# A recommendation tower on one core: GpSimd folds before it gathers in a group's first duo

## Chip, cores and metric

One core of one Trainium2 chip runs the whole kernel. The metric is the device time of one execution in microseconds; lower is better. Time before: 1720.88 us, the median of three runs (1719.58 to 1720.91).

## What is computed

For 1024 examples, 32 embedding rows of 32 numbers are looked up by index. Then comes a compressed interaction network of two layers, and a small MLP over its pooled maps and 16 dense features:

```python
e = stack([tbl_f[ids[:, f]] for f in range(32)], axis=1)        # 1024 x 32 x 32
# _cin_forward(e, filters): x0 = prev = e, and for each of two filters W
z = einsum('bhd,bmd->bhmd', x0, prev).reshape(b, h * m, d)
cur = relu(einsum('bpd,pn->bnd', z, W[0]))                      # 128 maps; prev = cur
# result: both layers' maps, summed over d                      # 1024 x 256
h = concatenate([result, dense_ctx], axis=1)                    # 1024 x 272
h = relu(h @ W_top1 + b_top1)                                   # 512
h = relu(h @ W_top2 + b_top2)                                   # 256
y = h @ W_top3                                                  # 1024 x 1
```

Layer 2 has 32 x 128 products per example and column d and takes most of the work. All in float32.

## The kernel before, in words

**Tiling.** The batch is cut into 8 tiles of 128 examples, and each tile's 32 columns d into 8 groups of 4, so there are 64 groups (`GROUPS`). A group has four tiles j of 128 examples. Two of them are a duo, so a group has two duos, and the duos are numbered n = 0 to 127 throughout. The engines run their own programs and meet at semaphores. Each group has 8 steps (0 to 3 for the first duo, 4 to 7 for the second), each for TensorE, ScalarE and VectorE.

**Layer 2.** TensorE multiplies the maps by the second filter for a block of four fields (`fill`, three matmuls of 512 columns, L911 to L913, since values are split into a high and a low part). In a step it fills two banks for ScalarE and then two for VectorE, of a ring of six. ScalarE multiplies its bank by the fields (L596) and writes four slices of 128 into a region of the tile `scaled`; its four steps i = 0 to 3 in a duo write regions 2, 3, 1, 0 (`REGIONS`). VectorE multiplies and adds its banks into a chain at column 1024 (`UPPER`) of `scaled` (L767). TensorE's ScalarE banks are only two, so it waits for ScalarE's `fill_scaled` of the step before ahead of each fill.

**Folding on GpSimd.** For each duo n, four things add up what was scaled: `add_by_transfer` (L392) issues a DMA that adds most of the upper half of `scaled` to the lower; it waits for ScalarE to end the duo. `add_chain` (L400) adds the chain's 128 columns. `fold_levels` halves the rest: level 0 with 1024 columns and level 1 with 512 (both L411), and L417 into `total`; it waits for the transfer of its own duo. `pool_group` (L425, L427, L429, L433) ends a group. Folding runs one duo behind: after the transfer of duo n is issued, `fold_levels(n - 1)` folds the duo in front. All of GpSimd's counts on the duo go to one semaphore, `folded`: the chain's add is the first of four, the levels the second and third, L417 the fourth.

**Who waits for it.** ScalarE's `group` waits ahead of step i of a duo for the transfer of the same duo one group earlier (i = 0) and for `folded` (`FOLDED_FOR`): the chain's add for i = 0, level 0 for i = 2, all for i = 3.

**Gathers.** Each duo also issues two indirect DMAs that fetch embedding rows (L384). 48 are issued ahead of the loop, the other 208 in the duos n = 0 to 103. ScalarE asks for a batch tile's rows at the start of the group that lies two ahead of its first.

**The next group's layer 1.** Within a group VectorE makes the products of fields for the next group (L728), ScalarE rounds them (L558, L566), and after step 3 VectorE takes what rounding left, `take_rests` (L734): `rests` = `pairs` minus `rounded`, all three in SBUF, 2560 columns. It signals `rests_ready`. TensorE multiplies the rests in step 5 (L854) and the last of them in step 6 (L832); ScalarE takes the maps (L542), VectorE their low part after step 6 (L740), and with that TensorE's next group may start.

**The order around the change.** GpSimd's loop is written out by hand: in a first duo (n even) transfer, two gathers, a wait for the rests of the next group (`rests_ready` at n // 2 + 2; not in the last group), the fold of duo n - 1, the chain add of n, then `pool_group` of the group in front. In a second duo (n odd): transfer, fold, two gathers, chain add.

Of the kernel before, what the change touches and what calls it, by code (L numbers as in the profile page):

```python
# [32 lines left out]
GROUPS = BATCH_TILES * GROUPS_OF_BT  # L33
# [18 lines left out]
DUOS = TILES // 2  # L52
# [25 lines left out]
def positive(count):  # L78

    return not isinstance(count, int) or count > 0  # L80
# [17 lines left out]
def dlrm_tower(nc, dense, ids, tables, w_top1, b_top1, w_top2, b_top2, w_top3, filter0, filter1, out):  # L98
# [3 lines left out]
    with ExitStack() as ctx:  # L102
# [6 lines left out]
        def sem(name):  # L109
            return ctx.enter_context(nc.semaphore(name))  # L110
# [106 lines left out]
        rests_ready = sem("rests_ready")  # L217
# [76 lines left out]
        def layer1_through(n):  # L294

            return sum(layer == 1 for _, layer, _ in mlp_steps[:n + 1])

        def steps_through(half, layer):

            return max(n + 1 for n, (h, l, _) in enumerate(mlp_steps) if (h, l) == (half, layer))  # L300
# [70 lines left out]
        def _(pool):  # L371
# [6 lines left out]
            def gather(bt, f):  # L378
                if bt == 1 and f == 0:
                    pool.wait_ge(ids_loaded, 16)  # L380
                if bt and f == 0:

                    pool.wait_ge(rows_gathered, bt * (16 * FIELDS))
                pool.indirect_dma_start(embedded[:, f, bt * WIDTH:(bt + 1) * WIDTH], None, tables[f][:, :],  # L384
                                        bass.IndirectOffsetOnAxis(ap=ids_all[:, bt, f:f + 1], axis=0)
                                        ).then_inc(rows_gathered, 16)

            def add_by_transfer(n):

                tiles = scaled[:, n % DUOS, :, :]  # L390
                pool.wait_ge(fill_scaled, (n + 1) * (2 * S_FILLS))
                pool.dma_start(tiles[:, :, MAPS:UPPER], tiles[:, :, UPPER + MAPS:2 * UPPER],  # L392
                               accum_op=ALU.add).then_inc(transferred[n % DUOS], 16)

            def add_chain(n, width=MAPS):

                tiles = scaled[:, n % DUOS, :, :]
                pool.wait_ge(fill_scaled, (n + 1) * (2 * S_FILLS))
                pool.wait_ge(chain_added, (n + 1) * V_ADDS)
                nc.gpsimd.tensor_tensor(tiles[:, :, 0:width], tiles[:, :, 0:width], tiles[:, :, UPPER:UPPER + width],  # L400
                                        ALU.add).then_inc(folded, 1)

            def fold_levels(n):

                G, duo = n // DUOS, n % DUOS
                tiles = scaled[:, duo, :, :]
                if n < GROUPS * DUOS - 1:
                    pool.wait_ge(transferred[duo], (G + 1) * 16)
                for k, width in enumerate((COLS, 256)):
                    pool.wait_ge(folded, n * FOLDS + 1 + k)  # L410
                    nc.gpsimd.tensor_tensor(tiles[:, :, 0:width], tiles[:, :, 0:width], tiles[:, :, width:2 * width],  # L411
                                            ALU.add).then_inc(folded, 1)
                pool.wait_ge(folded, n * FOLDS + 3)
                if positive(G - 1):
                    pool.wait_ge(pooled1_added, G)
                here = total[:, G % 2, duo * 2 * MAPS:(duo + 1) * 2 * MAPS].rearrange("p (j n) -> p j n", j=2)
                nc.gpsimd.tensor_tensor(here, tiles[:, :, 0:MAPS], tiles[:, :, MAPS:2 * MAPS],  # L417
                                        ALU.add).then_inc(folded, 1)

            def pool_group(G):  # L420

                tile = total[:, G % 2, :]
                steps = G * POOLINGS
                pool.wait_ge(folded, (G + 1) * (DUOS * FOLDS))
                nc.gpsimd.tensor_scalar(out=tile, in0=tile, scalar1=0.0, scalar2=None, op0=ALU.max).then_inc(total_added, 1)  # L425
                pool.wait_ge(total_added, steps + 1)
                nc.gpsimd.tensor_tensor(tile[:, 0:HALF], tile[:, 0:HALF], tile[:, HALF:COLS], ALU.add).then_inc(total_added, 1)  # L427
                pool.wait_ge(total_added, steps + 2)
                nc.gpsimd.tensor_tensor(tile[:, 0:MAPS], tile[:, 0:MAPS], tile[:, MAPS:HALF], ALU.add).then_inc(total_added, 1)  # L429
                pool.wait_ge(total_added, steps + POOLINGS)  # L430
                pool.wait_ge(pooled1_added, G + 1)
                acc = pooled1[:, G // GROUPS_OF_BT * MAPS:(G // GROUPS_OF_BT + 1) * MAPS]
                nc.gpsimd.tensor_tensor(acc, tile[:, 0:MAPS], acc, ALU.add).then_inc(pooled1_added, 1)  # L433

            def fold_pooled(bt):

                wide = pooled0_wide[:, bt * COLS:(bt + 1) * COLS]
                pool.wait_ge(pooled0_added, (bt + 1) * GROUPS_OF_BT + 1)
                nc.gpsimd.tensor_tensor(wide[:, 0:HALF], wide[:, 0:HALF], wide[:, HALF:COLS],
                                        ALU.add).then_inc(pooled_folded, 1)  # L440
                pool.wait_ge(pooled_folded, 2 * bt + 1)
                nc.gpsimd.tensor_tensor(pooled0[:, bt, :], wide[:, 0:P], wide[:, P:2 * P],
                                        ALU.add).then_inc(pooled_folded, 1)
# [7 lines left out]
            for n in range(GROUPS * DUOS - 1):  # L451
                add_by_transfer(n)
                first = FIELDS + AHEAD + n * GATHERS
                if n % DUOS == 0:
                    for bt, f in rows[first:first + GATHERS]:
                        gather(bt, f)
                    if n < (GROUPS - 1) * DUOS:

                        pool.wait_ge(rests_ready, n // DUOS + 2)
                    if n:  # L460
                        fold_levels(n - 1)
                    add_chain(n)
                    if n:
                        pool_group(n // DUOS - 1)
                else:
                    fold_levels(n - 1)
                    if n % (GROUPS_OF_BT * DUOS) == GROUPS_OF_BT * DUOS - 1:
                        fold_pooled(n // (GROUPS_OF_BT * DUOS))
                    for bt, f in rows[first:first + GATHERS]:
                        gather(bt, f)  # L470
                    add_chain(n)
# [564 lines left out]
```

## Time and profile before

| | |
|---|---|
| median of three runs | 1720.88 us |
| the profiled execution | 1721.33 us |
| its span | 1719.6 us |
| TensorE matmul busy | 1678.3 us (98%) |
| VectorE busy | 1539.1 us (90%) |
| ScalarE busy | 1413.8 us (82%) |
| GpSimd busy | 1414.7 us (82%) |
| granted TensorE clock, mean | 0.999 |

The engines are PE (TensorE; PEld its weight loads), DVE (VectorE), ACT (ScalarE), POOL (GpSimd) and SP. L911 is line 911 of the kernel. Busy times are of one profiled execution; the engine's idle time before an instruction is put down to what ended it. Spans on POOL are rough: an operation queued behind a DMA issue can show a start before that issue's end.

### The profile page before, as it was taken

The numbers are of one execution on the slowest core, as the hardware profiler recorded it, in microseconds if no ns is written. First come the engines' busy times: TensorE is split into PE (matmuls) and PEld (weight loads), VectorE is DVE, ScalarE is ACT, GpSimd is POOL, SyncE is SP. The second block draws the span as 40 slices with busy tenths as digits, with TensorE's granted clock in tenths as the row PEclk, the third lists the DMA queues.
The fourth block names the chain that finished last, engine by engine and source line by source line (L and its number), as shares of the span: only waits on it lengthen the run. The fifth ranks groups of instructions, "written<-read, shape, count | busy, mean of one in ns | idle before, by whom it ended". The sixth has DMA issues, their size and how long they took to land.

```text
span 1719.6 us, 35333 instructions
## 1 busy us (share of the span) xinstructions
PE 1678.3 (98%) x7163; PEld 1334.2 (78%) x7163; DVE 1539.1 (90%) x4457; ACT 1413.8 (82%) x4710; POOL 1414.7 (82%) x1174
## 2 busy tenths in 40 slices
PE   2999999999999999999999999999999999999998
PEld 1788888888888888888888888888888888888883
DVE  3899999999999999999999999999999999999982
ACT  2788888888888888888888888888888888888882
POOL 7688888988998898898898888889889867656664
PEclk9999999999999999999999999999999999999999
DMA  4565666566566566566566656656656656565540
GB/s 103 129 149 130 143 147 139 135 146 150 127 147 157 121 150 156 124 147 148 132 141 146 143 134 143 150 127 149 160 119 149 153 128 141 143 136 133 143 87 0
DMA packets 121831, 232.36 MB, mean 135 GB/s; under 512 B 17784, under 2 KB 39608, under 8 KB 121801
## 3 DMA queue, kind: packets, MB, share of 16 engines
q0 software_dynamic: 42736, 120.74, 38.7%
q1 hardware_dynamic: 78242, 110.57, 19.9%
q10 hardware_dynamic: 823, 0.75, 0.1%
q14 instruction: 24, 0.20, 0.0%
q8 instruction: 6, 0.10, 0.0%
HBM read 107.22 MB, written 8.26 MB: 67 GB/s over the span
## 4 chain that ended last, share of the span: by engine, by line
PE 95%; POOL 3%; issue 1%; DVE 0%; ACT 0%; DMA 0%; POOLq 0%; DVEq 0%
PE inner L911 27%; PE inner L913 27%; PE inner L912 27%; PE maps_sum L854 3%; PE maps_sum L851 3%; PE maps_sum L850 3%; POOL embedded L384 1%; PE maps_sum L832 1%; POOL scaled L411 1%; PE inner L983 1%; PE inner L892 1%; PE maps_sum L821 0%; POOL scaled L400 0%; POOL total L425 0%; POOL total L417 0%
## 5 line engine op out<-in xcount | busy, mean ns | idle before, releaser
L596 ACT ACTIVATE scaled<-inner,fields 128x128 f32<-128x128 f32 x4096 | 1115.0, 385 | 232.7 <-PE inner L913 207.2
L767 DVE SCALAR_TENSOR_TENSOR scaled<-inner,fields,scaled 128x128 f32<-128x128 f32 x4096 | 1103.8, 341 | 117.7 <-PE inner L913 87.1
L911 PE MATMUL inner<-filter_high,maps_low 128*128 128x512 f32 x2048 | 814.3, 398 | 1.0 <-DVE maps_low L740 1.0
L913 PE MATMUL inner<-filter_high,maps_high 128*128 128x512 f32 x2048 | 808.6, 395 | 0.0
L912 PE MATMUL inner<-filter_low,maps_high 128*128 128x512 f32 x2048 | 807.5, 394 | 0.0
L411 POOL TENSOR_TENSOR scaled<-scaled 128x1024 f32<-128x1024 f32 (+1 forms) x256 | 508.2, 1985 | 55.3 <-DVE rests L734 45.2
L911 PEld LDWEIGHTS inner<-filter_high,maps_low 128*128 128x128 f32 x2048 | 385.6, 188 | 100.5 <-issue 9.4
L913 PEld LDWEIGHTS inner<-filter_high,maps_high 128*128 128x128 f32 x2048 | 385.3, 188 | 90.6
L912 PEld LDWEIGHTS inner<-filter_low,maps_high 128*128 128x128 f32 x2048 | 386.3, 189 | 85.9
L384 POOL DMA_INDIRECT embedded<-in_tbl,ids_all x256 | 371.7, 1452 | 72.7 <-issue 67.9
L392 POOL DMA_DIRECT2D scaled<-scaled x127 | 166.4, 1310 | 127.5 <-ACT scaled L596 124.2
L728 DVE TENSOR_TENSOR pairs<-pairs,spread 128x1280 f32<-128x1280 f32 x126 | 186.6, 1481 | 0.0
L734 DVE TENSOR_TENSOR rests<-pairs,rounded 128x2560 fp32r<-128x2560 f32 (+1 forms) x64 | 177.8, 2779 | 0.8 <-ACT rounded L566 0.8
L558 ACT ACTIVATE rounded<-pairs 128x1024 fp32r<-128x1024 f32 x126 | 130.0, 1093 | 0.0
L417 POOL TENSOR_TENSOR total<-scaled 128x256 f32<-128x256 f32 x128 | 94.6, 739 | 10.1
L400 POOL TENSOR_TENSOR scaled<-scaled 128x256 f32<-128x256 f32 x128 | 100.0, 781 | 0.2
L851 PE MATMUL maps_sum<-rounded,filter_high 128*128 128x512 f32 x252 | 99.1, 393 | 0.0
L850 PE MATMUL maps_sum<-rounded,filter_low 128*128 128x512 f32 x252 | 99.1, 393 | 0.0
L425 POOL TENSOR_SCALAR total<-total 128x512 f32<-128x512 f32 x64 | 95.7, 1495 | 0.1
L854 PE MATMUL maps_sum<-rests,filter_high 128*128 128x512 f32 x252 | 68.8, 395 | 0.0
L854 PEld LDWEIGHTS maps_sum<-rests,filter_high 128*128 128x128 f32 x252 | 47.3, 188 | 11.4
L850 PEld LDWEIGHTS maps_sum<-rounded,filter_low 128*128 128x128 f32 x252 | 47.3, 188 | 11.2
(88 smaller groups left out, 663.0 us busy)
## 6 DMA issues: line engine op xcount, KB each, us to landing
scaled<-scaled POOLq DMA_DIRECT2D x127, 896.0 KB, 7.5
pairs<-wrapped_fields SPq DMA_DIRECT2D x313, 256.0 KB, 8.3
repeated<-wrapped_fields SPq DMA_DIRECT2D x63, 256.0 KB
wrapped_fields<-early_t SPq DMA_DIRECT2D x126, 64.0 KB
embedded<-in_tbl,ids_all POOLq DMA_INDIRECT x256
top<-in_W_top SPq DMA_DIRECT2D x2, 256.0 KB
top<-in_W_top SPq DMA_DIRECT2D x1, 512.0 KB
pairs<-wrapped_fields ACTq DMA_DIRECT2D x2, 256.0 KB, 4.7
```

Of the source, the lines that this page charges most:

```text
L384: pool.indirect_dma_start(embedded[:, f, bt * WIDTH:(bt + 1) * WIDTH], None, tables[f][:, :], bass.IndirectOffsetOnAxis(ap=ids_all[:, bt, ...
L392: pool.dma_start(tiles[:, :, MAPS:UPPER], tiles[:, :, UPPER + MAPS:2 * UPPER], accum_op=ALU.add).then_inc(transferred[n % DUOS], 16)
L411: nc.gpsimd.tensor_tensor(tiles[:, :, 0:width], tiles[:, :, 0:width], tiles[:, :, width:2 * width], ALU.add).then_inc(folded, 1)
L596: last = nc.scalar.activation(scaled[:, duo, a, at:at + MAPS], s_banks[a][:, c * MAPS:(c + 1) * MAPS], ACT.Copy, scale=fields[:, par, j, i ...
L728: nc.vector.tensor_tensor(blocks, blocks, again, ALU.mult).then_inc(pairs_ready, 1)
L734: nc.vector.tensor_tensor(rests[:, first - ROUNDED:, :], pairs[:, par, first:, :], rounded[:, first - ROUNDED:, :].bitcast(fp32), ALU.subt ...
L767: nc.vector.scalar_tensor_tensor(out=acc, in0=v_banks[step % 2 * 2 + a][:, c * MAPS:(c + 1) * MAPS], scalar=fields[:, par, duo * 2 + a, h: ...
L850: nc.tensor.matmul(maps_sum[:, :], filter0_low[:, at, :], rounded[:, at, :], start=(t == 0), stop=False)
L854: nc.tensor.matmul(maps_sum[:, :], filter0_high[:, at, :], rests[:, at, :], start=False, stop=False).then_inc(block_contracted, 1)
L911: nc.tensor.matmul(y[:, :], low, filter1_high[:, cols], start=True, stop=False)
L912: nc.tensor.matmul(y[:, :], high, filter1_low[:, cols], start=False, stop=False)
L913: nc.tensor.matmul(y[:, :], high, filter1_high[:, cols], start=False, stop=True).then_inc(inner_ready, 1)
```

## The change

In a first duo (n even, n > 0) the fold of the duo in front and `pool_group` stand straight behind the transfer's issue, then come the two gathers, then the chain add. The wait for `rests_ready` is gone. For n = 0 there is nothing to fold: transfer, gathers, chain add. The second duo is as before, and so is everything on the other engines.

```diff
                 if n % DUOS == 0:
+                    if n:
+                        fold_levels(n - 1)
+                        pool_group(n // DUOS - 1)
                     for bt, f in rows[first:first + GATHERS]:
                         gather(bt, f)
-                    if n < (GROUPS - 1) * DUOS:
-
-                        pool.wait_ge(rests_ready, n // DUOS + 2)
-                    if n:
-                        fold_levels(n - 1)
                     add_chain(n)
-                    if n:
-                        pool_group(n // DUOS - 1)
                 else:
```

## Rows read from the trace of the kernel before

**Rows 1.** The page, busy time, share of the span and instructions of each engine.
```profile
PE 1678.3 (98%) x7163; PEld 1334.2 (78%) x7163; DVE 1539.1 (90%) x4457; ACT 1413.8 (82%) x4710; POOL 1414.7 (82%) x1174
```

**Rows 2.** Busy time in one millisecond: stretch, its length, then each engine.
```profile
300.00:1300.00 1000.00, 1000.00 (x4324) 806.25 (x4323) 929.99 (x2716) 853.15 (x2868) 887.14 (x718) 1.00 0.62 142
```

**Rows 3.** Waits: who, for whom, us in total, times, longest.
```profile
POOL scaled L411 <- DVE rests L734: 45.2, 11, 4.2
```

**Rows 4.** Timeline of POOL: start, duration, instruction, idle before and releaser.
```profile
798.34 0.74 POOL L417 TENSOR_TENSOR total<-scaled 128x256 f32<-128x256 f32 x1
...
800.61 0.98 POOL L384 DMA_INDIRECT embedded<-in_tbl,ids_all  x1 [0.30 <-issue]
801.61 0.76 POOL L400 TENSOR_TENSOR scaled<-scaled 128x256 f32<-128x256 f32 x1
803.77 1.33 POOL L392 DMA_DIRECT2D scaled<-scaled  x1 [1.41 <-ACT scaled L596]
805.41 1.08 POOL L384 DMA_INDIRECT embedded<-in_tbl,ids_all  x1 [0.30 <-issue]
806.78 3.10 POOL L384 DMA_INDIRECT embedded<-in_tbl,ids_all  x1 [0.30 <-issue]
809.88 2.44 POOL L411 TENSOR_TENSOR scaled<-scaled 128x1024 f32<-128x1024 f32 x1
812.40 1.29 POOL L411 TENSOR_TENSOR scaled<-scaled 128x512 f32<-128x512 f32 x1
813.77 0.74 POOL L417 TENSOR_TENSOR total<-scaled 128x256 f32<-128x256 f32 x1
814.46 0.74 POOL L400 TENSOR_TENSOR scaled<-scaled 128x256 f32<-128x256 f32 x1
815.18 1.50 POOL L425 TENSOR_SCALAR total<-total 128x512 f32<-128x512 f32 x1
...
818.12 0.46 POOL L433 TENSOR_TENSOR filter_full<-total,filter_full 128x128 f32<-128x128 f32 x1
818.52 1.32 POOL L392 DMA_DIRECT2D scaled<-scaled  x1
...
829.22 1.34 POOL L392 DMA_DIRECT2D scaled<-scaled  x1 [1.46 <-ACT scaled L596]
```

**Rows 5.** Timeline of DVE in the same stretch.
```profile
806.22 2.81 DVE L734 TENSOR_TENSOR rests<-pairs,rounded 128x2560 fp32r<-128x2560 f32 x1
808.95 4.22 DVE L767 SCALAR_TENSOR_TENSOR scaled<-inner,fields,scaled 128x128 f32<-128x128 f32 x16
...
816.44 0.68 DVE L740 SCALAR_TENSOR_TENSOR maps_low<-maps_sum,maps_high 128x512 fp32r<-128x512 f32 x1
```

**Rows 6.** Timeline of ACT: steps 6, 0 and 2.
```profile
812.45 2.18 ACT L596 ACTIVATE scaled<-inner,fields 128x128 f32<-128x128 f32 x8 [1.55 <-PE inner L913]
...
818.26 2.18 ACT L596 ACTIVATE scaled<-inner,fields 128x128 f32<-128x128 f32 x8 [0.61 <-PE inner L913]
...
823.95 2.18 ACT L596 ACTIVATE scaled<-inner,fields 128x128 f32<-128x128 f32 x8 [0.71 <-PE inner L913]
```

**Rows 7.** Timeline of PEld, the weight loads.
```profile
810.39 0.88 PEld L854 LDWEIGHTS maps_sum<-rests,filter_high 128*128 128x128 f32 x4
...
817.25 0.19 PEld L911 LDWEIGHTS inner<-filter_high,maps_low 128*128 128x128 f32 x1 [0.15 <-issue]
...
820.62 0.19 PEld L911 LDWEIGHTS inner<-filter_high,maps_low 128*128 128x128 f32 x1
```

**Rows 8.** Timeline of POOL and DVE where the gathers are over.
```profile
1442.47 2.81 DVE L734 TENSOR_TENSOR rests<-pairs,rounded 128x2560 fp32r<-128x2560 f32 x1
...
1439.96 1.20 POOL L392 DMA_DIRECT2D scaled<-scaled  x1 [4.70 <-ACT scaled L596]
1445.38 3.78 POOL L411 TENSOR_TENSOR scaled<-scaled 128x1024 f32<-128x1024 f32 x2 [4.21 <-DVE rests L734]
```

**Rows 9.** L734 from 60 to 1400 us: duration in ns, least, median, most.
```profile
L734 DVE TENSOR_TENSOR rests<-pairs,rounded x53: 2806/2812/2816, 68.0 to 1391.5; 128x2560 fp32r<-128x2560 f32 x53
```

## The prediction

> **What bounds the kernel now.** I read the busy shares first. TensorE's matmuls fill 98% of the span, VectorE 90%, ScalarE and GpSimd 82% each [rows 1]. In the millisecond from 300 to 1300 us the matmuls are busy for all of it at the full granted clock [rows 2]. So nothing that GpSimd does can make the middle faster: its waits cost nothing there. A change on GpSimd can only leave that as it is, or put a hole into TensorE's stream. The question is which deadlines it meets.
>
> Next the list of waits. GpSimd waits 45.2 us for VectorE's rests, in just 11 places [rows 3]. The removed wait stands in 63 duos, yet it shows in 11. The timeline of GpSimd tells why: while there are gathers, the second gather of a first duo takes 3.10 us where the same instruction in the other duo takes 0.98, and it covers the rests (806.22, 2.81 us, end 809.03) [rows 4, 5]. It ends 0.85 us after them, so it hardly moved while they ran. The wait's time hides in the gather; it isn't a saving of the wait alone.
>
> **What GpSimd has to deliver.** From code and timeline, per group: (a) the chain add of a group's first duo (L400) must be done before ScalarE writes region 2 in step 0 of the next group (its wait on `folded`); (b) level 0 of the duo in front before step 6, the whole fold before step 7. Before: (a) L400 ends 814.46+0.74 = 815.20, and ScalarE starts step 0 at 818.26: 3.06 us to spare. (b) level 0 ends 809.88+2.44 = 812.32, ScalarE starts step 6 right after, at 812.45 [rows 4, 6]. The change moves (b) forward by over a microsecond and (a) back. (b) isn't costing TensorE anything now, so the gain there is nil.
>
> **The new order, step by step,** in the group that starts its transfer at 803.77. ScalarE sets that time, and GpSimd is free before it (L400 ends 802.37), so it stands.
> Transfer issue 1.33: 805.10. Level 0, 2.44: 807.54 [rows 4]. VectorE wants to start the rests at 806.22, both inputs in SBUF. No row shows a fold beside the rests; the nearest is the gather that stood still for them. Bounds for what the overlap costs GpSimd: 0 (no conflict) to 2.81 plus two hand-overs. One hand-over is 0.10: rests end 1445.28, fold starts 1445.38 [rows 8]. I take the upper end, 3.01, because the gather's excess of 2.1 us, with its start 0.56 after the rests, is a full stop and no slow-down.
> So: rests 807.64 to 810.45, level 1 at 810.55. Then by the spacings of before: level 1 to L417 1.37 (811.92), L417 and gap 0.78 (812.70), L425's start to L433's end 818.58-815.18 = 3.40 (816.10). Two gathers and the chain add behind a finished op, as in the second duo: L417's end 799.08 to L400's end 802.37 = 3.29, so 819.39 [rows 4]. In this place no rests stand beside the gathers, so 1.08 and 0.98 hold. Add 0.07 for the semaphore: ScalarE may start step 0 at 819.46 instead of 818.26, 1.20 us late.
>
> Does TensorE feel it? ScalarE's step 0 empties the two banks that TensorE refills in its step 1. The second bank is free at 818.26+2.18 = 820.44, and TensorE loads weights for it at 820.62 [rows 6, 7]. A semaphore takes about 0.13 from VectorE to a weight load (L740 ends 817.12, the load of L911 starts 817.25 with 0.15 idle ahead of it) [rows 5, 7]. So there is 0.05 us of slack, and 1.15 us per group become a hole. It doesn't wear off: TensorE late means ScalarE's step 3 late by the same, and the next transfer with it. The loop is transfer issue, GpSimd's duo, ScalarE step 0, TensorE's bank, the rest of four steps, next transfer issue: 15.62 + 0.07 + 2.18 + 0.13 + (829.22-820.62 = 8.60) = 26.60 us. A group of before takes 829.22-803.77 = 25.45 [rows 4, 6, 7]. ScalarE can't catch up, as its steps 2 onward wait for TensorE, which is late itself. The two ways to the loss, 26.60-25.45 = 1.15 and 1.20-0.05 = 1.15, agree.
>
> **The delay of the rests themselves.** They start 1.42 late (807.64 instead of 806.22). TensorE's L854 loads at 810.39 and could at 809.16: 1.23 spare, 0.19 lost. VectorE's two chains behind end at 813.17+1.42 = 814.59; step 6's eight ops then end near 816.7, L740 0.2 late, no more than TensorE already is [rows 5, 7]. These 0.19 don't add to the 1.15: a TensorE that waits here starts the next group later, so ScalarE's lateness against it shrinks by as much; the 26.60 of the loop stays.
> The Trainium skill (SBUF — State Buffer, Who interferes with whom) says that a VectorE instruction with two SBUF inputs and a GpSimd instruction that reads SBUF exclude each other, and that the one which starts first keeps the shared port to its end. By it the rests wait for level 0, as in my sum. If the fold stopped for the rests in mid-flight instead, the 0.19 at L854 would be 0 and the hole in step 1 the full 1.15: the same sum. The trace shows the side where VectorE started first (3.10 us), not the other.
>
> **Where it counts.** The first-duo fold with rests beside it is in n = 2, 4, ... 124, 62 groups. Gathers end with n = 103 (48 ahead, 208 in twos), so n = 2 to 102, 51 groups, carry the 2.5 us of gathers. In the last 11: transfer 1439.96+1.20+2.44+0.10 = 1443.70 against 1442.47, rests 1.23 late, the spare is 1.23: nothing [rows 8]; L400 ends 2.5 us sooner and is in time. n = 126 has no rests beside it and the same ops in another order; the tail stays. The gathers start about 10.8 us later (816.25 for 805.41) in GpSimd's queue and behind the same transfer; ScalarE asks for their rows over two groups (50 us) later, so nothing. The second duo's transfer goes out at about 819.4 instead of 818.52, its level 0 ends near 823.2, ScalarE needs it at step 2, which began at 823.95 and now later [rows 6]: nothing. GpSimd's own work then is 25.45 - 1.4 (idle ahead of the transfer) - 2.1 (gather stood still) + 3.0 = 25.0 us, so it isn't the bound by throughput; order makes it late.
>
> **Sum.** 51 x 1.15 = 58.7. The profiled execution took 1721.33 (span 1719.6 and 1.7 around it): 1780.0. It lies 0.45 above the median of the runs, 1720.88, so 1779.5. With hand-overs at nothing the hole is 0.95 and the time 1769; with 0.25 more on gathers or hand-overs, 1793. The likeliest case's own range is 1764 to 1795. I say 1779.
>
> **Rivals.**
> 1. *The fold and the rests don't hinder each other* (not slower). For it: the rests last 2806 to 2816 ns in 53 cases, though a first gather (805.41, 1.08) still runs when they start [rows 9, 4]. Against: the second gather's 3.10. Then L400 ends 819.39-3.01+0.08 = 816.46, 1.8 before ScalarE's need: no hole, nothing gained, 1721. It decides once GpSimd stops for less than 3.01-1.15 = 1.86 us. 15%.
> 2. *VectorE doesn't get in between level 0 and level 1*, because GpSimd's next op is queued. The rests start at 807.54+1.37+0.10 = 809.01, end 811.82, reach the weight load at 811.95: 1.56 per group. That exceeds 1.15 and so replaces it. In the last 11 groups 1.23+1.37-1.23 = 1.37. 51 x 1.56 + 11 x 1.37 = 95: 1816. For it: the two ops are only 0.08 apart. Against: VectorE has been asking since 806.22, and the lock must be free in that gap. 12%.
> 3. *Only part of the hole appears*: the stop is shorter than a full rests, or a hand-over overlaps. With a stop of 2.36 instead of 3.01, 0.50 per group and 51 x 0.50 = 25.5: 1746. The gather's full stop speaks against. 9%.
> 4. *VectorE is locked out until the burst of GpSimd ends*, some microseconds per group: above 1830. 3%.
> 5. *Faster*: only if TensorE's stream has room in it that GpSimd causes. The one regular gap is 0.15 us ahead of L911 at a group's start, after VectorE's L740 and not GpSimd [rows 7]: 62 x 0.09 is 5 us at most. 2%.
> The forecast has the remaining 59%.
>
> **Range and chances.** 1740 to 1820 takes in the forecast, rival 2 and rival 3, and leaves out rivals 1, 4 and 5. A measurement of this kernel tells 0.2% (3.4 us) from no change. Faster 2%, within it 15%, slower 83%.
>
> **What would show it.** In a group of the changed kernel, between 200 and 1380 us: (1) level 0 right behind the transfer, level 1 some 3 us after level 0's end; (2) the rests start at level 0's end, 1.4 us later after their chain than before, still 2.81 long; (3) both gathers short, about 1.0, and L400 ending 15.6 after the transfer's issue; (4) ScalarE's first step idle, released by GpSimd's L400, about 50 times; (5) TensorE's weight load L911 waiting for ScalarE about 0.95 in step 1, and 0.2 ahead of L854; (6) groups 26.6 apart until 1430 us, then 25.4. It is wrong if level 1 follows level 0 at 0.08 beside the rests (rival 1), or if the rests start behind level 1 or later (rivals 2 and 4).

## The result

The changed kernel takes 1764.78 us (median of 4 runs, 1764.64 to 1765.93) against 1720.24 for the kernel before beside it: 1.0258 times, 95% interval 1.0244 to 1.0271. It is slower by 44.5 us. I had said 1779, a loss of 58.7.

The page of the changed kernel, from its head, its engines, its chain and its costliest groups. Four lines fewer stand ahead of the helpers, so L592 is the old L596, L730 the old L734, L850 the old L854 and L907 the old L911.

```profile
span 1762.9 us, 35333 instructions
...
PE 1705.6 (97%) x7163; PEld 1324.9 (75%) x7163; DVE 1591.7 (90%) x4457; ACT 1410.1 (80%) x4710; POOL 1464.8 (83%) x1174
...
PE 37%; DVE 20%; issue 17%; POOL 14%; DMA 5%; ACT 5%; DVEq 1%; ACTq 0%; POOLq 0%
...
L411 POOL TENSOR_TENSOR scaled<-scaled 128x1024 f32<-128x1024 f32 (+1 forms) x256 | 695.7, 2717 | 10.2
```

The chain that ended last had been TensorE for 95% of its length; now GpSimd, VectorE and ScalarE are in it. GpSimd's L411 is busy 695.7 us, and it is not more work: the instruction waits inside its own span (the two levels of one group are shown below). The waits of TensorE's weight loads and of ScalarE say where that comes out:

```profile
ACT scaled L592 <- DMA embedded<-in_tbl,ids_all: 78.7, 46, 2.3
PEld inner L907 <- ACT scaled L592: 60.0, 102, 1.2
...
ACT scaled L592 <- POOL scaled L400: 10.5, 6, 2.3
...
PEld inner L907 <- issue: 10.0, 59, 0.3
```

102 waits of TensorE are two per group in 51 groups, where the kernel before had none. ScalarE's wait is put down to the gathers' DMA 46 times and to L400 only 6 times. That label decides nothing by itself; the first experiment does.

One group in the timelines of the four engines, POOL first (start, duration, instruction, idle before it and releaser):

```profile
826.94 1.32 POOL L392 DMA_DIRECT2D scaled<-scaled  x1 [1.78 <-ACT scaled L592]
827.75 6.83 POOL L411 TENSOR_TENSOR scaled<-scaled 128x1024 f32<-128x1024 f32 x2
834.65 0.74 POOL L417 TENSOR_TENSOR total<-scaled 128x256 f32<-128x256 f32 x1
835.49 1.50 POOL L425 TENSOR_SCALAR total<-total 128x512 f32<-128x512 f32 x1
...
838.44 0.46 POOL L433 TENSOR_TENSOR filter_full<-total,filter_full 128x128 f32<-128x128 f32 x1
839.05 1.10 POOL L384 DMA_INDIRECT embedded<-in_tbl,ids_all  x1 [0.16 <-DVE scaled L763]
840.45 0.97 POOL L384 DMA_INDIRECT embedded<-in_tbl,ids_all  x1 [0.30 <-issue]
841.42 0.77 POOL L400 TENSOR_TENSOR scaled<-scaled 128x256 f32<-128x256 f32 x1
...
853.20 1.31 POOL L392 DMA_DIRECT2D scaled<-scaled  x1 [1.83 <-ACT scaled L592]
...
829.66 3.76 DVE L730 TENSOR_TENSOR rests<-pairs,rounded 128x2560 fp32r<-128x2560 f32 x1
...
842.51 2.17 ACT L592 ACTIVATE scaled<-inner,fields 128x128 f32<-128x128 f32 x8 [1.71 <-DMA embedded<-in_tbl,ids_all]
...
833.56 0.88 PEld L850 LDWEIGHTS maps_sum<-rests,filter_high 128*128 128x128 f32 x4
...
840.42 0.19 PEld L907 LDWEIGHTS inner<-filter_high,maps_low 128*128 128x128 f32 x1 [0.17 <-issue]
...
843.70 0.19 PEld L907 LDWEIGHTS inner<-filter_high,maps_low 128*128 128x128 f32 x1 [0.66 <-ACT scaled L592]
...
844.73 0.19 PEld L907 LDWEIGHTS inner<-filter_high,maps_low 128*128 128x128 f32 x1 [0.50 <-ACT scaled L592]
```

The second POOL line merges the two levels of the fold. Apart, they are:

```profile
827.75 2.98 POOL L411 TENSOR_TENSOR scaled<-scaled 128x1024 f32<-128x1024 f32 x1
...
830.80 3.77 POOL L411 TENSOR_TENSOR scaled<-scaled 128x512 f32<-128x512 f32 x1
```

Against [rows 4 to 7]: both gathers are short now (1.10 and 0.97), but the two levels take from the transfer's end, 828.26, to 834.58, that is 6.32 us instead of 3.81. The rests, 2.81 us each time before, last 3.76 here: the recorded span includes 0.95 us of standing still. L400 ends at 842.19, 15.25 us after the transfer's issue (11.43 before), ScalarE's step 0 starts at 842.51, and two weight loads of TensorE's step 1 wait 0.66 and 0.50. From transfer to transfer it is 853.20 - 826.94 = 26.26 us, where it was 25.45. Over the 51 groups with gathers, from the transfer of n = 2 to that of n = 104, it is 1340.3 us, and 1298.0 before: 42.3 of the 43.3 us by which the span grew. The next 11 groups grew by 280.7 - 280.1 = 0.5 together. Nearly all the groups grew alike by 0.8. Five took 26.5 to 26.9, and in these L400 ended 15.5 to 15.9 after the issue instead of 15.2: from its end to the next transfer's issue it is 11.0 in every one of the 51.

### The profile page after: what moved, and what is told of

Same layout as the page of the kernel before. It is cut to its first block, busy times and chain, and to the rows that moved or that the text cites. A ratio compares the mean times of both kernels' runs of the same rounds, so it can differ in the third digit from the quotient of the medians.

```text
span 1762.9 us, 35333 instructions
## 1 busy us (share of the span) xinstructions
PE 1705.6 (97%) x7163; PEld 1324.9 (75%) x7163; DVE 1591.7 (90%) x4457; ACT 1410.1 (80%) x4710; POOL 1464.8 (83%) x1174
## 4 chain that ended last, share of the span: by engine, by line
PE 37%; DVE 20%; issue 17%; POOL 14%; DMA 5%; ACT 5%; DVEq 1%; ACTq 0%; POOLq 0%
DVE scaled L763 17%; PE inner L907 10%; PE inner L909 10%; PE inner L908 10%; POOL embedded L384 6%; DMA embedded<-in_tbl,ids_all 5%; POOL scaled L411 5%; ACT scaled L592 5%; DVE rests L730 3%; PE maps_sum L846 2%; PE maps_sum L847 2%; POOL scaled L400 1%; DVEq L760 1%; POOL scaled L392 1%; POOL total L425 1%
## 5 line engine op out<-in xcount | busy, mean ns | idle before, releaser
L592 ACT ACTIVATE scaled<-inner,fields 128x128 f32<-128x128 f32 x4096 | 1113.3, 388 | 270.0 <-PE inner L909 158.5
L907 PE MATMUL inner<-filter_high,maps_low 128*128 128x512 f32 x2048 | 824.7, 403 | 16.9 <-ACT scaled L592 11.9
L411 POOL TENSOR_TENSOR scaled<-scaled 128x1024 f32<-128x1024 f32 (+1 forms) x256 | 695.7, 2717 | 10.2
L907 PEld LDWEIGHTS inner<-filter_high,maps_low 128*128 128x128 f32 x2048 | 385.1, 188 | 159.7 <-ACT scaled L592 60.0
L384 POOL DMA_INDIRECT embedded<-in_tbl,ids_all x256 | 262.4, 1025 | 67.1 <-issue 51.0
L730 DVE TENSOR_TENSOR rests<-pairs,rounded 128x2560 fp32r<-128x2560 f32 (+1 forms) x64 | 236.7, 3698 | 0.8 <-ACT rounded L562 0.8
L554 ACT ACTIVATE rounded<-pairs 128x1024 fp32r<-128x1024 f32 x126 | 135.6, 1089 | 7.3 <-DVE pairs L724 4.3
L417 POOL TENSOR_TENSOR total<-scaled 128x256 f32<-128x256 f32 x128 | 94.5, 738 | 10.0
L400 POOL TENSOR_TENSOR scaled<-scaled 128x256 f32<-128x256 f32 x128 | 101.4, 792 | 0.4
L425 POOL TENSOR_SCALAR total<-total 128x512 f32<-128x512 f32 x64 | 96.0, 1499 | 6.1
L850 PE MATMUL maps_sum<-rests,filter_high 128*128 128x512 f32 x252 | 69.0, 395 | 0.1
L850 PEld LDWEIGHTS maps_sum<-rests,filter_high 128*128 128x128 f32 x252 | 47.2, 188 | 11.6 <-DVE rests L730 0.5
```

What stands on the lines that cost most here:

```text
L554: nc.scalar.activation(rounded[:, 0:FULL - ROUNDED, cols], pairs[:, par, ROUNDED:FULL, cols], ACT.Copy).then_inc(pairs_rounded, 1)
L592: last = nc.scalar.activation(scaled[:, duo, a, at:at + MAPS], s_banks[a][:, c * MAPS:(c + 1) * MAPS], ACT.Copy, scale=fields[:, par, j, i ...
L730: nc.vector.tensor_tensor(rests[:, first - ROUNDED:, :], pairs[:, par, first:, :], rounded[:, first - ROUNDED:, :].bitcast(fp32), ALU.subt ...
L907: nc.tensor.matmul(y[:, :], low, filter1_high[:, cols], start=True, stop=False)
```

## The experiments

The theory: GpSimd's chain add (L400), pushed behind pool_group and two gathers, closes a loop of transfer issue, GpSimd, ScalarE's step 0, TensorE's banks and the next transfer issue, longer than TensorE's own 25.45 us. Rival A: ScalarE waits for the gathered rows, as the label says. Rival B: the rests, held up by the fold, are what costs.

**Which semaphore ScalarE waits for.** In a first duo the chain's add goes ahead of the gathers:

```diff
                     if n:
                         fold_levels(n - 1)
                         pool_group(n // DUOS - 1)
+                    add_chain(n)
                     for bt, f in rows[first:first + GATHERS]:
                         gather(bt, f)
-                    add_chain(n)
```

> The changed kernel with the chain's add moved ahead of the two gathers in a first duo: transfer, fold, pool_group, chain add, gathers. Loop theory (ScalarE's step 0 waits for the chain's add, which ends 15.25 us after the transfer's issue in the changed kernel): the add ends about 2.5 us sooner, the hole of 0.81 us per group is gone, 1720 to 1722 us. Rival A (ScalarE waits for rows that the late gathers bring, as the profile of the changed kernel labels its 78.7 us): the gathers end no sooner, 1764 or more. Rival B (the rests held up by the fold are what costs): stays near 1764, since fold and rests still overlap.

Measured: 1722.88 us (1.0016 times before, 1.0006 to 1.0025). The gathers stand where they stood or later in the group, and all but 2.4 of the 44.5 us are gone. Rival A falls, and so does rival B as the main cause, since fold and rests overlap as in the changed kernel:

```profile
829.33 1.31 POOL L392 DMA_DIRECT2D scaled<-scaled  x1 [0.99 <-ACT scaled L592]
830.14 6.78 POOL L411 TENSOR_TENSOR scaled<-scaled 128x1024 f32<-128x1024 f32 x2
...
841.20 0.74 POOL L400 TENSOR_TENSOR scaled<-scaled 128x256 f32<-128x256 f32 x1
842.10 1.11 POOL L384 DMA_INDIRECT embedded<-in_tbl,ids_all  x1 [0.16 <-issue]
```

L411 is as long as in the changed kernel (6.78), L400 ends at 841.94, 12.61 after the transfer's issue. The label in the profile names the last of several semaphores by its own order: the rows had been there, the count on `folded` had not. A part of what is left has a place too. Six of the 51 groups took about 25.62 us instead of 25.45, and in the group behind each of them TensorE's L850 waited for the rests, 1.15 us in total. A seventh wait, 0.52, stands in the group of n = 106. So rival B's price exists, at the edge of the rests' slack, and it is at most these 1.7 us in the whole run. In this trace the 51 groups took only 0.4 us more together than before (1298.4), so where the rest of the 2.4 us comes from is not shown.

**The same from the other side, one operation more.** Between gathers and chain add GpSimd makes one more addition that nobody reads:

```diff
+        spare_out = sb("spare_out", [P, 256])
...
                     for bt, f in rows[first:first + GATHERS]:
                         gather(bt, f)
+                    if n:
+                        pool.wait_ge(high_ready, FILLS)
+                        nc.gpsimd.tensor_tensor(spare_out[:, :], filter1_high[:, 0:256].bitcast(fp32),
+                                                filter1_high[:, 256:512].bitcast(fp32), ALU.add)
                     add_chain(n)
```

> The changed kernel with one more GpSimd addition (128x256, like L417: 0.74 us, 0.70 from start to start) between the gathers and the chain's add, into a tile that nobody reads. Loop theory: it goes into the loop one for one while there are gathers: 51 x 0.70 = 36 us more than the changed kernel, 1800 us. Rival A (ScalarE waits for the rows of the gathers): the gathers don't move, 1765 us.

Measured: 1803.22 us (1.0479, 1.0461 to 1.0496), 38.4 us above the changed kernel. A usual group takes 26.94 us instead of 26.24: 0.70 more, for an operation that takes 0.70 from start to start, and 51 of them are 36 us. One group, at 1432 us, took 29.11, with its add 0.6 later and 1.5 us more behind it: TensorE waited 1.50 us for ScalarE there, and its granted clock then read 0.57 from 1432.5 to 1436.5. What GpSimd does ahead of that add is in the time one for one.

**And 1.38 us less.** The chain's add stands between the two gathers:

```diff
-                    for bt, f in rows[first:first + GATHERS]:
+                    for k, (bt, f) in enumerate(rows[first:first + GATHERS]):
                         gather(bt, f)
-                    add_chain(n)
+                        if k == 0:
+                            add_chain(n)
+                    if not rows[first:first + GATHERS]:
+                        add_chain(n)
```

> The changed kernel with the chain's add between the two gathers of a first duo. Loop theory: it ends 1.38 us sooner, 13.9 us after the transfer's issue; a hole appears only beyond 14.4 (25.45 minus the 11.01 us that the rest of the loop takes in the changed kernel), so none: 1721 to 1723 us. Rival (each microsecond on GpSimd costs its share, no threshold): the gain is at most the 0.8 us per group scaled by 1.38 of 3.5, some 1748 us.

Measured: 1722.63 us (1.0009, 0.9999 to 1.0018). The add ends at 842.86 + 0.77 = 843.63, 13.92 after its transfer's issue at 829.71, and this group has no hole. So the threshold lies between 13.9 and 15.2 us, where 25.45 less the rest of the loop puts it at 14.4. Three groups of this run narrow it down: in them the add ended 14.6 after the issue, TensorE waited 0.3 us each time, and the group took 25.58. The groups with the add at 14.3 took no longer than the others. That is the threshold that the rival denies.

**The change in halves.** First the fold straight behind the transfer and no wait, with pool_group left behind the chain's add:

```diff
                     if n:
                         fold_levels(n - 1)
-                        pool_group(n // DUOS - 1)
                     for bt, f in rows[first:first + GATHERS]:
                         gather(bt, f)
                     add_chain(n)
+                    if n:
+                        pool_group(n // DUOS - 1)
```

> One half of the change alone: fold straight behind the transfer and no wait, but pool_group behind the chain's add as before. Loop theory: the chain's add ends about 3.5 us sooner than in the changed kernel (11.7 us after the transfer's issue), no hole, 1720 to 1722 us, though the fold holds up the rests by about 1 us as in the changed kernel. Rival B (the held-up rests cost): near 1764.

Measured: 1721.58 us (1.0007, 0.9997 to 1.0016). The add ends 11.70 us after the transfer's issue (840.09 - 828.39). Then the other half, the order of before with its wait, but pool_group ahead of the chain's add:

```diff
                     if n:
                         fold_levels(n - 1)
+                        pool_group(n // DUOS - 1)
                     add_chain(n)
-                    if n:
-                        pool_group(n // DUOS - 1)
```

> The other half alone: the order of before with its wait, but pool_group ahead of the chain's add. Loop theory: the add ends 14.95 us after the transfer's issue, 0.30 sooner than in the changed kernel, so the group takes 25.96 us instead of 26.26: 51 x 0.51 = 26 us more than before, 1746 us. In the last 11 groups it ends 14.2 after, no hole. Rival B: rests undisturbed, so 1720.

Measured: 1762.24 us (1.0241, 1.0224 to 1.0258), 16 us more than I expected and nearly the whole loss. VectorE in the first half, and POOL, VectorE and ScalarE in the second (L732 are the rests there, L594 ScalarE's scaling):

```profile
830.91 3.95 DVE L731 TENSOR_TENSOR rests<-pairs,rounded 128x2560 fp32r<-128x2560 f32 x1
```

```profile
825.87 1.33 POOL L392 DMA_DIRECT2D scaled<-scaled  x1 [1.85 <-ACT scaled L594]
...
828.89 3.37 POOL L384 DMA_INDIRECT embedded<-in_tbl,ids_all  x1 [0.30 <-issue]
832.25 3.82 POOL L411 TENSOR_TENSOR scaled<-scaled 128x1024 f32<-128x1024 f32 x2
...
840.34 0.74 POOL L400 TENSOR_TENSOR scaled<-scaled 128x256 f32<-128x256 f32 x1
...
828.59 2.81 DVE L732 TENSOR_TENSOR rests<-pairs,rounded 128x2560 fp32r<-128x2560 f32 x1
...
834.81 2.18 ACT L594 ACTIVATE scaled<-inner,fields 128x128 f32<-128x128 f32 x8 [1.82 <-POOL scaled L411]
...
841.41 2.17 ACT L594 ACTIVATE scaled<-inner,fields 128x128 f32<-128x128 f32 x8 [1.69 <-POOL scaled L400]
```

In the first half the rests are held up by 1.14 us (3.95 instead of 2.81) and the time is that of before. In the second they are undisturbed (2.81) and 41.5 us are lost. That ends rival B as the main cause. It also shows what I left out of the expectation: I took the spacing of an undisturbed group. Once ScalarE's step 0 is late, VectorE starts its group late with it, and the rests come 2.72 us after the transfer's issue (828.59 - 825.87) instead of 2.45. The second gather, which stands still beside them, lasts 3.37 instead of 3.10, and all behind it moves. L400 ends 15.21 after the issue, not 14.95, and the group takes 26.24. The loop feeds itself for those 0.26 us; nothing of the kind stands in the changed kernel, where GpSimd's first level starts before the rests. Here the profile labels the wait with L400 itself, 50 times, since no gather lies just ahead of it.

The wait alone, taken out of the kernel before:

```diff
-                    if n < (GROUPS - 1) * DUOS:
-
-                        pool.wait_ge(rests_ready, n // DUOS + 2)
```

> The kernel before without the wait for rests_ready, its order kept (transfer, gathers, fold, chain add, pool_group). Loop theory: the second gather stands still beside the rests anyway, so the wait binds in the last 11 groups only, where the fold then goes ahead of the rests and these start up to 1.2 us late, inside their slack: 1720 to 1722 us. Rival B (without the wait GpSimd holds up the rests and that costs): slower by 2 us or more.

Measured: 1721.42 us (1.0008, 0.9999 to 1.0018): no difference that can be told, although in the last groups the fold now goes first and the rests last 3.83 us there (from 1443.02) instead of 2.81.

**The wait kept, the order changed:**

```diff
+                    if n < (GROUPS - 1) * DUOS:
+                        pool.wait_ge(rests_ready, n // DUOS + 2)
                     if n:
                         fold_levels(n - 1)
                         pool_group(n // DUOS - 1)
```

> The changed kernel with the wait for rests_ready put back ahead of the fold. Loop theory: level 0 no longer runs while VectorE gets ready, so the chain's add ends 1.5 to 1.9 us later than in the changed kernel: the group takes 27.8 to 28.1 us, 1840 to 1857 us; the rests are undisturbed at 2.81 us. Rival B (the held-up rests cost): faster than the changed kernel, towards 1720.

Measured: 1873.91 us (1.0891, 1.0873 to 1.091), 17 us above the upper end. The direction and most of the size are the loop's; in the new order the removed wait would cost another 109 us. The group times in the trace come in three kinds, about 27.5, 28.0 and 29.6 us. In the first the add ends 16.5 us after the issue, in the second 17.0, and the 11.0 behind it are those of the changed kernel; these 34 groups average 27.83, the lower end of what I had expected. The third has its add at 17.0 too in nearly all cases, but 12.6 behind it, and there TensorE's clock was low. In one such group it waited 1.99 us for ScalarE and then ran so (stretch, length, PE busy, granted clock, DMA share, GB/s):

```profile
820.00:823.50 3.50, 3.50 (x9) 0.51 1.06 190
824.80:840.00 15.20, 15.20 (x67) 1.00 0.66 168
```

0.51 is the lower of the two levels, 1.2 GHz. Matmuls start 0.43 us apart there instead of 0.23. The trace has 17 such stretches of 3.4 us in the loop, one in nearly every third group, and 17 groups of the third kind, 29.59 us on average. 17 x (29.59 - 27.83) = 30 us and 51 x (27.83 - 25.45) = 121 make the 151 that the 51 groups took more (1449.4 - 1298.0). The two holes of the changed kernel, 0.66 and 0.50 us of its weight loads, bring no such stretch in its loop.

**The conflict itself.** VectorE's rests take their second input from a bank of PSUM, the memory of TensorE's results, and no more from SBUF; they have the same 2560 columns. What they compute is then something else than the rest of rounding. The short call ahead of the loop (`first == FULL`) keeps its inputs. Once in the changed kernel, once in the kernel before:

```diff
-                nc.vector.tensor_tensor(rests[:, first - ROUNDED:, :], pairs[:, par, first:, :],
-                                        rounded[:, first - ROUNDED:, :].bitcast(fp32),
+                if first == FULL:
+                    nc.vector.tensor_tensor(rests[:, first - ROUNDED:, :], pairs[:, par, first:, :],
+                                            rounded[:, first - ROUNDED:, :].bitcast(fp32),
+                                            ALU.subtract).then_inc(rests_ready, 1)
+                    return
+                again = repeated_half.rearrange("p (o c) -> p o c", o=1).to_broadcast((P, 2 * BLOCKS, HALF))
+                nc.vector.tensor_tensor(rests[:, :, :].rearrange("p t (h c) -> p (t h) c", h=2),
+                                        pairs[:, par, :, :].rearrange("p t (h c) -> p (t h) c", h=2), again,
                                         ALU.subtract).then_inc(rests_ready, 1)
```

> The changed kernel with VectorE's rests taking their second input from a PSUM bank, so what they compute is another thing than the rounding rest; 2560 columns as before. Loop theory with an exclusive port: level 1 follows level 0 at once, the chain's add ends about 2.5 us sooner (12.8 us after the transfer's issue), rests last 2.8 us, 1720 to 1722 us. Rival (order alone, the two don't hinder each other through the second SBUF input): stays at 1764.

Measured: 1720.99 us (1.0003, 0.9993 to 1.0012). POOL, then VectorE:

```profile
829.23 1.31 POOL L392 DMA_DIRECT2D scaled<-scaled  x1 [2.03 <-ACT scaled L592]
830.03 4.33 POOL L411 TENSOR_TENSOR scaled<-scaled 128x1024 f32<-128x1024 f32 x2
...
831.72 2.81 DVE L736 TENSOR_TENSOR rests<-pairs,spread 128x2560 fp32r<-128x2560 f32 x1
```

The fold runs through in 3.82 us from the transfer's end (830.54 to 834.36), beside a VectorE operation of the same length. It takes 2.5 us less than in the changed kernel, and the loss is gone with it. Only where the second input is read, and with it the values, has changed.

> The kernel before with the same rests as in the run above. Port theory: the second gather of a first duo drops from 3.10 us to about 1.0 and GpSimd then waits some 2 us for the rests instead; time the same, 1720 to 1722 us. Rival (the long gather is something else than the port, such as the transfer's descriptors): it stays at 3.1 us.

Measured: 1720.77 us (one run). The second gather, beside those rests, and the wait behind it, which is now real (L740 are the rests here):

```profile
831.77 0.98 POOL L384 DMA_INDIRECT embedded<-in_tbl,ids_all  x1 [0.30 <-issue]
834.16 3.78 POOL L411 TENSOR_TENSOR scaled<-scaled 128x1024 f32<-128x1024 f32 x2 [1.42 <-DVE rests L740]
```

0.98 us instead of 3.10: it was the same conflict.

**A gain elsewhere?** TensorE's one regular gap in the kernel before stands ahead of L911 at a group's start [rows 7]. VectorE's split of the maps moves forward in step 6:

```diff
                                                        op0=ALU.mult, op1=ALU.add).then_inc(chain_added, 1)
+                        if more1 and step == SPLIT_AFTER and n == 4:
+                            split_maps(G + 1, 1 - par)
...
-                    if more1 and step == SPLIT_AFTER:
-                        split_maps(G + 1, 1 - par)
```

> The kernel before, with VectorE's split of the maps (L740) moved from behind its eight operations of step 6 to behind the fifth of them, so that it ends about 0.8 us sooner. It aims at the one regular gap that TensorE has in the kernel before, 0.15 us of its weight loads ahead of L911 at a group's start, 0.09 us in the matmuls, 62 times. If that gap is VectorE's: 5 us less, 1715 us. If it is something of TensorE's own at that place: 1720.

Measured: 1720.53 us (0.9998, 0.9989 to 1.0007). The gap did vanish from the weight loads, and the 51 groups took 1297.2 us instead of 1298.0. So the gap was VectorE's. But in the kernel before the matmuls themselves had none there:

```profile
817.13 0.40 PE L913 MATMUL inner<-filter_high,maps_high 128*128 128x512 f32 x1
817.37 0.40 PE L911 MATMUL inner<-filter_high,maps_low 128*128 128x512 f32 x1
```

They start 0.24 us apart, as elsewhere; the 0.09 us that rival 5 and my expectation counted are not in the trace. Closing the gap is worth no more than 1 us. None of the ten kernels is faster than the one before.

## Why the prediction came out as it did

The direction, the place and the loop were right; the size was 14 us too large, and it came from terms of the sum. The group came out 0.34 us too long (26.60 for 26.26), 17 us over 51 groups; five longer groups and what lies outside the 51 give some 3 back. One term missed the other way, 0.25 too small, so the total hides a part of the largest miss, 0.42. The two ways to the loss that I let agree are no check on each other: both are 819.46 + 2.18 + 0.13 - 820.62.

- *The order of waits and what GpSimd has to deliver*: right. Level 0 forward brought nothing (first half alone, 1.0007), the chain's add back cost all. The time is set by when L400 ends and not, but for under 2 us, by when the rests do, as the halves show.
- *The stop of GpSimd by the rests*: the term was too large. I had two full hand-overs around 2.81 us, 3.01, in place of the 0.08 between the levels: 2.93 more than the 3.81 us of before. Measured, the two levels take 6.32, which is 2.51 more, so the term was 0.42 too large. Of these, about 0.2 lie ahead of the rests' end (6.48 after the transfer's issue instead of 6.68) and 0.23 behind it (1.16 to the end of level 1 instead of 1.39). The rests stood still until about level 0's end and no longer: 3.76 - 2.81 = 0.95 after 829.66 is 830.61, and level 0's record ends at 827.75 + 2.98 = 830.73. Level 1 ends 834.58 - 833.42 = 1.16 after the rests and is 1.29 long alone: either a part of it was done already, or GpSimd could go on before the rests' recorded end; the trace doesn't tell. The 0.10 from [rows 8] was taken between a semaphore and an idle GpSimd; here, where the instruction stood in line, it wasn't paid.
- *The signs*: level 1 was to come some 3 us after level 0 and the rests at 2.81 us. In the record level 1 stands 0.08 behind level 0 and the rests start at 829.66, before level 0's end; both waits are inside the spans (3.77 instead of 1.29, 3.76 instead of 2.81). Taken by its words, my sign of being wrong, level 1 at 0.08 beside the rests, has come. It was badly put: the durations, and not the starts, tell rival 1 from the forecast.
- *From L417 to L425* 0.84 instead of 0.78; L425 to L433's end 3.41 (3.40), gathers and add 3.29 (3.29). So GpSimd's part is 15.25 instead of 15.62 (-0.01 - 0.42 - 0.01 + 0.06 + 0.01).
- *From L400 to ScalarE*: the term was too small, 0.32 instead of 0.07, which no row had given. ScalarE's program has other waits between that one and the first multiplication of step 0. The trace records them from 842.22 to 842.46; in the kernel before they ran at 816.67 to 816.91, beside the work of the step before. Ahead of step 6 only one is recorded, and in the run of the second half it takes 0.12 there (level 0's end at 834.69 to 834.81).
- *From ScalarE to TensorE and back to the transfer*: 2.17 as said; then 0.05 instead of 0.13 to the weight load (844.68 to 844.73), and 853.20 - 844.73 = 8.47 instead of 8.60. Together 15.25 + 0.32 + 2.17 + 0.05 + 8.47 = 26.26, what the trace shows; I had 26.60. The 0.13 of the last term are the weight load's lead over its matmul, which the hole uses up. From the load of L911 (820.62) to the second matmul behind it 0.47 us passed before, and 0.34 pass now (from 844.73):

```profile
820.85 0.40 PE L911 MATMUL inner<-filter_high,maps_low 128*128 128x512 f32 x1
821.09 0.39 PE L912 MATMUL inner<-filter_low,maps_high 128*128 128x512 f32 x1
...
844.73 0.50 PE L907 MATMUL inner<-filter_high,maps_low 128*128 128x512 f32 x1
845.07 0.39 PE L908 MATMUL inner<-filter_low,maps_high 128*128 128x512 f32 x1
```

- *L854 0.19 late*: missed. The rests end at 833.42, 6.48 after the transfer's issue, and the weight load comes at 6.62, as it did before (810.39 - 803.77). The shorter hand-over is the reason. As I had argued, this term didn't enter the loop.
- *Where it counts*: 51 groups, right; the last 11 took 0.5 us more together, where I had forecast none. It is one wait of TensorE's L850 for the rests, 0.51 us, in the group of n = 106.
- *The hole in step 1*, 0.95 said: weight loads 840.42 to 844.73 are 4.31 apart, 817.25 to 820.62 were 3.37: 0.94. The 0.13 that the matmuls get back come behind it.
- *Rival 1* (no conflict, 1721) is what the run with one SBUF input is, and its time came out as worked out, 1720.99. *Rival 2* (rests behind level 1) didn't come: their 2.81 us of work, counted back from their end, begin at 830.61, and level 0's record ends at 830.73. *Rival 3* named a shorter stop as a way to a smaller loss; that is the direction in which the sum missed, with 2.51 for 2.93.

The Trainium skill (SBUF — State Buffer, Who interferes with whom) was drawn on for the side that the trace before didn't show, that GpSimd's operation, started first, keeps the port. The trace agrees: the rests, 2.81 us, take 3.76 when level 0 has started, and 2.81 with one input in PSUM. The same section says that a VectorE instruction with at most one SBUF input, outside the perf modes that use both ports, does not contend, and that holds here for a fold (3.82) and a gather (0.98).

## What to carry to other kernels

An engine that is never the bound still has deadlines. Before moving work on it, list for each of its results who waits for it and when, and follow the latest one round the loop; here 3 us of slack on one small addition were spent on 3.4 us of pooling, although nothing waited for the pooling. A wait that shows little in the profile may be covered by another stall with the same cause, so removing it removes nothing. And where the profile names a DMA as the releaser of an engine that waits for several things, move one of them and look again.

## What the runs showed of the hardware

A VectorE subtraction with both inputs in SBUF and GpSimd stop each other in both directions: a gather goes from 0.98 to 3.10 us when the subtraction runs first, the subtraction from 2.81 to 3.76 when GpSimd's addition does. The stalled instruction's recorded span grows (GpSimd's second level from 1.29 to 3.77), and no wait is listed. I hadn't expected that it costs so little to pass the port on: TensorE got the rests on time. Nor did I expect the clock. Where the loop made a group 2.4 us longer than TensorE's own 25.45 (27.83), 3.4 us at the lower level followed in nearly every third group; where it was 1.5 us (26.94), once in 51 groups, in one that was itself longer; where it was 0.8 (26.24), never.
